# Causal attention by query tiles: scores with queries on partitions, row maxima as exp bias, probabilities turned by TensorE, V halves as one weight

## The chip, the cores and the metric

One core of a Trainium2 chip. The time is device microseconds of one execution of the whole kernel. The table below gives the runs of the kernel before and its one profiled execution.

## The reference

Four sequences of 1,024 tokens with 128 channels. A layer norm with modulation, a causal attention with 16 heads of 64 channels, an output product that is gated and added, a second layer norm, and two layers of windowed attention with an MLP. The change lies in the causal attention:

```python
q, k, v = jnp.einsum('bsx,xAnh->Abnsh', input, w)
q = q + q_bias[:, None, :]
a = jnp.einsum('bnqh,bnkh->bnqk', q, k) * h ** (-0.5)
...
a = a + relative_causal(pos_scores)
mask = jnp.tril(jnp.ones((s, s), dtype=bool))
a = jax.nn.softmax(jnp.where(mask, a, NEG_INF), axis=-1)
o = jnp.einsum('bnqk,bnkh->bqnh', a, v).reshape(b, s, n * h)
out = o @ (out_kernel * (fan_in * fan_out) ** (-0.25)) + out_bias
```

Both kernels write the positional term as further channels of q and k, so that the scores are one product. Both keep fp32 accuracy with split operands: each of two factors is a high part in fp32r and a low part, and a product is three matmuls (high by high, high by low, low by high).

## The kernel before

`add_attention` runs 64 heads (4 sequences by 16) in a hardware loop of 16 iterations. An iteration has two groups `q` of two heads `e` each. A head is 12 steps `s` (`STEPS`): query half `c` of 512 columns against key tile `j` of 128, for which only the columns from the diagonal on are computed (512, or 384, 256, 128 at the diagonal). The order is written out by hand for each engine.

Scores stand with keys on partitions and queries along the columns. The softmax needs a maximum per query before the exp, and a query is a column there. So the maxima are made apart, one head ahead: `max_piece` (L556 to L567) computes a rough product with queries on partitions, in 12 `PIECES` of up to 512 columns, VectorE reduces each (L773), TensorE turns the maxima into a row (L572), and a DMA puts the row as channel 96 into `qh` (L501), so that the score product subtracts it itself. Channels 64 to 95 are the positional ones, with a sum of two parts made by VectorE and GpSimd (L754 to L756, L858).

In step s TensorE does the scores of step s+1 (L581 to L585, two banks `st`), pieces of maxima of the next head, a projection of the next group (`project`, `PROJ_AT`), and the output product of step s-1 (`outputs`, L588 to L600): `vh` by `ph`, `vl` by `ph`, `vh` by `pl`, into `po[c]`. V's tiles hold V of head 0, a block of ones, and V of head 1; the ones make the sums of the softmax on the other 64 rows. ScalarE runs the exp twice, once to fp32 `p32` (L707), once to fp32r `ph` (L709). The low part `pl = p32 - ph` is on VectorE (L789) or, for steps 0, 2, 7 and 8, on GpSimd (L849). The sums go by DMA to a few partitions, VectorE inverts them (L794), and they come back by DMA as rows `rb`; GpSimd scales (L871). Once a group, `wo` by `ot` is accumulated into X (L607, L799).

Before the loop, the first group's ten projections run through the one bank `g0`, each waiting for its readers, then all 12 pieces of maxima and the first scores. Masks are added by a bf16 matmul with an identity as weight (L566, L585).

Of the kernel before, what the change touches and what calls it, by code (L numbers as in the profile page):

```python
# [5 lines left out]
F32 = mybir.dt.float32  # L6
F32R = mybir.dt.float32r
# [21 lines left out]

STEPS = [(c, j) for c in range(S // CH) for j in range(4 * (c + 1))]  # L30

PIECES = [(i, 0, min(P * (i + 1), CH)) for i in range(TILES)] + [(i, CH, P * (i + 1) - CH) for i in range(4, TILES)]
NS, NPC = len(STEPS), len(PIECES)

def _half(c, j):

    return max(0, P * j - CH * c)

# [18 lines left out]
def add_mod_and_weights(nc, m, i, scratch):  # L58

    with ExitStack() as ctx:  # L60
# [15 lines left out]
        masks = sb("masks32", [P, 4 * P])  # L76
# [58 lines left out]
        def _(dve):  # L135
# [21 lines left out]
            dve.tensor_copy(m.identb[:, :], m.ident[:, :])  # L157
            dve.tensor_copy(m.sel[:, :, :], sel32[:, :, :])
            dve.tensor_copy(m.masks[:, :], masks[:, 0:2 * P])
            for k in range(2):  # L160
                part = masks[:, 2 * P + P * k:3 * P + P * k].unsqueeze(1).broadcast_to([P, LH // 2, P])
                dve.tensor_copy(m.lmask[:, k, :].rearrange("p (q w) -> p q w", w=P), part)
# [134 lines left out]

def allocate_attention(nc, ctx):
# [4 lines left out]
    a.vh = [sb(f"vh{p}", [P, TILES, 3, DH], F32R) for p in range(2)]  # L304
    a.vl = [sb(f"vl{p}", [P, TILES, 3, DH], F32R) for p in range(2)]
    a.ph = sb("ph", [P, 3, CH], F32R)
    a.pl = sb("pl", [P, 3, CH], F32R)
    a.ou = [sb(f"ou{e}", [P, S]) for e in range(2)]
# [9 lines left out]
def prepare_attention(m, i):  # L318
# [3 lines left out]
    def work(nc, ctx, sem):  # L322
        tables_in, high, settled, gates = sem("tables_in"), sem("position_high"), sem("settled"), sem("gates")
        T = slice(DH, DH + FREQS)
        tk = a.ou[0]

        def sync(sp):
            sp.dma_start(tk[T, :], i["tk"]).then_inc(tables_in, 16)
            sp.dma_start(a.qa[:, :], i["qa"]).then_inc(tables_in, 16)

        def between(act, n):

            h = n - 2
            if h == 0:
                act.wait_ge(tables_in, 32)
# [3 lines left out]
        def gpsimd(pool):  # L339
            for h in range(SLOT):  # L340
                ones = pool.memset(a.kh[h][96:97, :].bitcast(F32), 1.0)

            ones.then_inc(settled, 1)
            pool.wait_ge(settled, 1)
            for p in range(2):
                pool.memset(a.vh[p][:, :, 1, :].bitcast(F32), 1.0)
                pool.memset(a.vl[p][:, :, 1, :].bitcast(F32), 0.0)
            for v in (a.vh[1], a.vl[1]):
                pool.memset(v[:, TILES - 1, 0:3:2, :].bitcast(F32), 0.0)
            pool.memset(a.ph[:, (NS - 1) % 3, :].bitcast(F32), 0.0)  # L350
            pool.memset(a.pl[:, (NS - 1) % 3, :].bitcast(F32), 0.0)
            pool.memset(a.ot[:, :], 0.0)
            pool.memset(a.rb[:, :], 0.0)
            pool.memset(a.ou[1][:, :], 0.0)
            pool.memset(a.den[:, 1, :], 1.0).then_inc(settled, 1)
            pool.wait_ge(settled, 2)

            pool.wait_ge(tables_in, 32)
# [4 lines left out]
            pool.wait_ge(settled, 3)  # L363
# [14 lines left out]
def add_attention(nc, m, i, scratch, dinv):  # L378

    ITERS = PAIRS // 2 * B
    PREP = 10  # L390
    with ExitStack() as ctx:
# [4 lines left out]

        a = m.att
        kh, kl, vh, vl, ph, pl, ou, den, rb, ot, qa, gate = (
            a.kh, a.kl, a.vh, a.vl, a.ph, a.pl, a.ou, a.den, a.rb, a.ot, a.qa, a.gate)
        qh = [sb(f"qh{h}", [P, S], F32R) for h in range(SLOT)]  # L400
        ql = [sb(f"ql{h}", [P, S], F32R) for h in range(SLOT)]
# [3 lines left out]
        qt = sb("qt", [P, 2, CH])  # L405
        vt = sb("vt", [P, S])
        p32 = sb("p32", [P, 3, CH])
        mxp = sb("mxp", [P, 2, NPC])
        mrow = sb("mrow", [TILES, 2, P], F32R)
        rcp = sb("rcp", [P, 2, TILES])  # L410
        st = [ps(f"st{k}") for k in range(2)]
        sm = [ps(f"sm{k}") for k in range(2)]
# [1223 lines left out]
```

## Time and profile before

| what | us |
|---|---|
| three runs, median (lowest to highest) | 2583.1 (2582.83 to 2586.84) |
| the profiled execution, its time | 2586.31 |
| its span from first to last instruction | 2584.5 |
| TensorE busy, matmuls (share of the span) | 2298.2 (89%) |
| VectorE busy | 2006.8 (78%) |
| ScalarE busy | 1633.3 (63%) |
| GpSimd busy | 1213.9 (47%) |
| mean granted TensorE clock | 0.949 |

The attention takes the span from some 80 us to some 1,570 us, its loop from 127.7 to 1,552 us. The two layers and the layer norms are the rest.
### The profile page before, as it was taken

The numbers are of one execution on the slowest core, as the hardware profiler recorded it, in microseconds if no ns is written. First come the engines' busy times: TensorE is split into PE (matmuls) and PEld (weight loads), VectorE is DVE, ScalarE is ACT, GpSimd is POOL, SyncE is SP. The second block draws the span as 40 slices with busy tenths as digits, with TensorE's granted clock in tenths as the row PEclk, the third lists the DMA queues.
The fourth block names the chain that finished last, engine by engine and source line by source line (L and its number), as shares of the span: only waits on it lengthen the run. The fifth ranks groups of instructions, "written<-read, shape, count | busy, mean of one in ns | idle before, by whom it ended". The sixth has DMA issues, their size and how long they took to land. (4 is left out here: it accounts for less than half of the span.)

```text
span 2584.5 us, 50243 instructions
## 1 busy us (share of the span) xinstructions
PE 2298.2 (89%) x14809; PEld 1737.5 (67%) x14875; DVE 2006.8 (78%) x3295; ACT 1633.3 (63%) x3896; POOL 1213.9 (47%) x903
## 2 busy tenths in 40 slices
PE   5599999999999999999999994788888878988877
PEld 2277777777777777777777771566665456766634
DVE  4488888888888888888888885787776567787755
ACT  2266666666666666666666661688886348888832
POOL 2255555555555555555555553344443124444410
PEclk9599999999999999999999996899999889899979
DMA  4000000000000000000000002011110001011100
GB/s 158 27 19 23 19 30 23 30 23 30 23 30 22 31 22 20 29 23 30 23 30 23 30 23 90 21 26 26 26 24 20 0 13 29 21 28 24 24 5 32
DMA packets 53093, 74.18 MB, mean 29 GB/s; under 512 B 24426, under 2 KB 31516, under 8 KB 52484
## 3 DMA queue, kind: packets, MB, share of 16 engines
q1 hardware_dynamic: 53060, 73.78, 9.7%
q8 instruction: 16, 0.26, 0.0%
q14 instruction: 17, 0.14, 0.0%
HBM read 48.32 MB, written 6.55 MB: 21 GB/s over the span
## 5 line engine op out<-in xcount | busy, mean ns | idle before, releaser
L707 ACT ACTIVATE p<-st 128x512 f32<-128x512 f32 (+3 forms) x769 | 377.1, 490 | 469.5 <-PE st L585 383.1
L773 DVE TENSOR_REDUCE mxp<-sm 128x1 f32<-128x512 f32 (+3 forms) x780 | 405.0, 550 | 120.2 <-PE sm L566 98.3
L849 POOL TENSOR_TENSOR pl<-p,ph 128x512 fp32r<-128x512 f32 (+1 forms) x256 | 294.2, 1149 | 348.3 <-ACT ph L709 326.3
L789 DVE TENSOR_TENSOR pl<-p,ph 128x512 fp32r<-128x512 f32 (+3 forms) x512 | 420.6, 838 | 18.1 <-ACT ph L709 15.9
L709 ACT ACTIVATE ph<-st 128x512 fp32r<-128x512 f32 (+3 forms) x769 | 373.4, 486 | 0.0
L1361 POOL TENSOR_TENSOR pb_l<-pb_l,rs_l 128x512 f32<-128x512 f32 x128 | 158.8, 1240 | 369.1 <-DVE rs_l L1309 369.1
L597 PE MATMUL po<-ph,vh 128*128 128x512 f32 (+3 forms) x769 | 312.2, 406 | 0.0
L600 PE MATMUL po<-pl,vh 128*128 128x512 f32 (+3 forms) x769 | 273.5, 356 | 9.7 <-DVE pl L789 9.7
L864 POOL TENSOR_TENSOR ql<-qf,qh 96x512 fp32r<-96x512 f32 x132 | 183.3, 1389 | 206.0 <-ACT qh L698 206.0
L563 PE MATMUL sm<-kh,qh 96*128 96x512 f32 (+3 forms) x780 | 271.9, 399 | 1.1 <-DVE mxp L773 1.1
L581 PE MATMUL st<-qh,kh 97*128 97x512 f32 (+3 forms) x769 | 267.9, 348 | 2.9 <-DMA qh<-mrow 2.9
L582 PE MATMUL st<-ql,kh 96*128 96x512 f32 (+3 forms) x769 | 268.6, 349 | 0.0
L583 PE MATMUL st<-qh,kl 96*128 96x512 f32 (+3 forms) x769 | 266.9, 347 | 0.0
L598 PE MATMUL po<-ph,vl 128*128 128x512 f32 (+3 forms) x769 | 265.1, 345 | 0.0
L1191 ACT ACTIVATE pb_l<-s_ps_l,nm_l,r_l 128x128 f32<-128x128 f32 x512 | 226.9, 459 | 0.0
L858 POOL TENSOR_TENSOR qf<-qf,qt 32x512 f32<-32x512 f32 x132 | 180.7, 1369 | 98.1 <-DVE qf L756 83.7
L600 PEld LDWEIGHTS po<-pl,vh 128*128 128x128 f32 x769 | 145.2, 189 | 48.4 <-DVE pl L789 30.1
L598 PEld LDWEIGHTS po<-ph,vl 128*128 128x128 f32 x769 | 146.3, 190 | 32.6 <-issue 15.3
L597 PEld LDWEIGHTS po<-ph,vh 128*128 128x128 f32 x769 | 147.9, 192 | 29.4 <-issue 15.3
L871 POOL TENSOR_TENSOR ot<-ou,rb 64x1024 f32<-64x1024 f32 x65 | 155.1, 2386 | 21.8 <-POOL pl L849 11.1
L563 PEld LDWEIGHTS sm<-kh,qh 96*128 96x128 f32 x780 | 154.2, 199 | 15.6 <-DVE mxp L773 3.7
L1092 PE MATMUL s_ps_l<-kT_l,qT_l 64*64 64x128 f32 x2112 | 151.0, 284 | 14.1 <-issue 10.8
(186 smaller groups left out, 5568.8 us busy)
## 6 DMA issues: line engine op xcount, KB each, us to landing
vs_l<-v_l SPq DMA_DIRECT2D x140, 128.0 KB, 2.3
wts<-split_weights SPq DMA_DIRECT2D x34, 512.0 KB, 3.4
rb<-denominators SPq DMA_DIRECT2D x64, 256.0 KB, 3.4
split_weights<-whl SPq DMA_DIRECT2D x2, 2048.0 KB, 7.0
wo<-in_wo_dram SPq DMA_DIRECT2D x34, 64.0 KB, 1.7
X<-in_xT_dram SPq DMA_DIRECT2D x1, 2048.0 KB
tab_of<-in_rot_dram SPq DMA_DIRECT2D x2, 1024.0 KB
out_dram<-X SPq DMA_DIRECT2D x4, 512.0 KB
```

What stands on the lines that cost most here:

```text
L563: mm = pe.matmul(out[:, 0:w], qh[slot][0:96, P * t:P * t + P], kh[slot][0:96, k0:k0 + w], start=True, stop=not diag)
L581: pe.matmul(out[:, 0:w], kh[slot][0:97, k], qh[slot][0:97, x], start=True, stop=False)
L582: pe.matmul(out[:, 0:w], kh[slot][0:96, k], ql[slot][0:96, x], start=False, stop=False)
L583: mm = pe.matmul(out[:, 0:w], kl[slot][0:96, k], qh[slot][0:96, x], start=False, stop=j < 4 * c)
L597: pe.matmul(out, hi, ph[:, s % 3, 0:w], start=(j == 0), stop=False)
L598: pe.matmul(out, lo, ph[:, s % 3, 0:w], start=False, stop=False)
L600: pe.matmul(out, hi, pl[:, s % 3, 0:w], start=False, stop=(j == 4 * c + 3)).then_inc(pv_done, 1)
L707: act.activation(p32[:, s % 3, 0:w], st[s % 2][:, 0:w], ACT.Exp)
L709: act.activation(ph[:, s % 3, 0:w], st[s % 2][:, 0:w], ACT.Exp).then_inc(pt_ready, 1)
L773: dve.tensor_reduce(mxp[:, par, p:p + 1], sm[p % 2][:, 0:PIECES[p][2]], AX.X, ALU.max).then_inc(mx_done, 1)
L789: dve.tensor_tensor(pl[:, s % 3, 0:w], p32[:, s % 3, 0:w], ph[:, s % 3, 0:w].bitcast(F32), ALU.subtract)\
L849: pool.tensor_tensor(pl[:, s % 3, 0:w], p32[:, s % 3, 0:w], ph[:, s % 3, 0:w].bitcast(F32), ALU.subtract)\
```

## The change

The attention is rewritten. A head is now eight stages `x`, one for each tile of 128 queries, in the order `ORDER` (tiles 6, 0, 7, 1, 4, 2, 5, 3), with queries on partitions and keys along the columns (128 to 1,024 of them, up to the diagonal).

- `scores`: three matmuls per up to 512 keys into one of two score banks, then a mask matmul with fp32r identity (`identr`, `nat`).
- VectorE reduces the tile's maximum, negated, from the score bank (`maximum`). ScalarE runs one exp per tile with this as bias, writes fp32 `p32`, and sums the row into `den` (`accum_out`). The separate product for the maxima, their turn, the DMA of the maxima, the ones in V and the DMA of the sums go.
- `turn`: TensorE turns `p32` in blocks of 128x128, up to four to a bank of three (`TURNS`, 12 groups, 36 blocks a head). ScalarE copies a group to `ph`, VectorE writes `pl` as the bank less `ph`; both buffers hold two query tiles side by side.
- `outputs`: for a pair of tiles, each key tile has V's high half and low half side by side as one weight of 128 columns, with `ph` and `pl` as moving operands of 256 (or 128) columns. The upper 64 rows of `po` are V's high half, the lower V's low half. ScalarE takes both out (`take_out`), GpSimd adds them (`combine`).
- The positional part is 64 channels wide, so VectorE's projection of q is one instruction and GpSimd's sum goes. GpSimd keeps the low part of q and the scaling.
- The inverted sums are written by single elements to DRAM (`"(t p) -> p t"`) and read back as rows.
- All projections and the output product go through one bank `g0` (`USES`), four uses of q, two each of k, v, turned v and output product for two heads.

```diff
-STEPS = [(c, j) for c in range(S // CH) for j in range(4 * (c + 1))]
-PIECES = [(i, 0, min(P * (i + 1), CH)) for i in range(TILES)] + [(i, CH, P * (i + 1) - CH) for i in range(4, TILES)]
+ORDER = [6, 0, 7, 1, 4, 2, 5, 3]
+TURNS = [(x, j, min(j + 4, ORDER[x] + 1)) for x in range(TILES) for j in range(0, ORDER[x] + 1, 4)]
...
+    USES = [[(1, "q", 1), (2, "k", 0), (3, "q", 0), (5, "k", 1), (6, "v", 0), (7, "vt", 0)],
+            [(1, "q", 1), (2, "o", 0), (3, "q", 0), (5, "o", 1), (6, "v", 1), (7, "vt", 1)]]
+    QH_AT, OUT_AT = (2, 4), {0: (1, 2), 1: (1, 3), 4: (0, 0), 5: (0, 1)}
+    LAST_TURN = [5, 6, 11, 12]
...
+        sc = [ps("scA", (P, S)), ps("scB")]
+        turned = [ps(f"turned{k}") for k in range(3)]
+        po, g0 = ps("po"), ps("g0")
...
+            def scores(x, qs, ks):
+                t = ORDER[x]
+                rows = slice(P * t, P * t + P)
+                for k0 in range(0, P * (t + 1), CH):
+                    k = slice(k0, min(k0 + CH, P * (t + 1)))
+                    mm = three(sc[x % 2][:, k], qh[qs][:, rows], ql[qs][:, rows], kh[ks][:, k], kl[ks][:, k],
+                               k.stop < rows.stop)
+                mm = pe.matmul(sc[x % 2][:, rows], m.identr[:, :], m.nat[:, :], start=False, stop=True)
+            def turn(n, x):
+                for p in turns(x):
+                    _, j0, j1 = TURNS[p]
+                    pe.wait_ge(pl_ready, NTURN * n + p + 1)
+                    for j in range(j0, j1):
+                        mm = pe.transpose(turned[p % 3][:, P * (j - j0):P * (j - j0) + P], p32[x % 2][:, P * j:P * j + P],
+                                          m.ident[:, :])
+            def outputs(n, k, e, q):
+                pe.wait_ge(pl_ready, NTURN * n + 3 + LAST_TURN[k])
+                pe.wait_ge(out_taken, 4 * n + k + 3)
+                for j in range(tile + 2):
+                    cols = slice(0 if j <= tile else P, 2 * P)
+                    w = v[q][:, j, e, :, :].rearrange("p a d -> p (a d)")
+                    pe.matmul(po[:, cols], w, ph[buf][:, j, cols], start=(j == 0), stop=False)
+                    mm = pe.matmul(po[:, cols], w, pl[buf][:, j, cols], start=False, stop=(j == tile + 1))
...
+                        for x in range(TILES):
+                            pe.wait_ge(exp_done, TILES * n + x + 1)
+                            if x < TILES - 2:
+                                scores(x + 2, e, 2 * q + e)
...
+                            if x in OUT_AT:
+                                outputs(n - back, k, (e + back) % 2, q if back == 0 or e == 1 else 1 - q)
+                            turn(n, x)
+                            for k, what, c in uses(e, x):
+                                g0_emptied(last, lc, g if last == "o" else g + 1)
...
+            def exp(n, x, e):
+                act.wait_ge(mx_ready, TILES * n + x + 1)
+                act.activation(p32[x % 2][:, 0:w], sc[x % 2][:, 0:w], ACT.Exp, bias=nm[:, x % 4:x % 4 + 1],
+                               accum_out=den[:, e, ORDER[x]:ORDER[x] + 1]).then_inc(exp_done, 1)
...
+                        for x in range(TILES):
+                            exp(n, x + 1, e)
+                            if x in OUT_AT:
+                                take_out(n - back, k, (e + back) % 2)
+                            high_part(n, x)
+                            if x in QH_AT:
+                                q_high(2 * n + 3 - c, c, 1 - e)
+                            for k, what, c in uses(e, x):
+                                use(NU * g + NF + k, what, c, 1 - q, 0)
...
+                        for x in range(TILES):
+                            maximum(n + (x + 2) // TILES, (x + 2) % TILES)
+                            if x == 0:
+                                reciprocal(n - 1, 1 - e)
+                            low_part(n, x)
+                            for k, what, c in uses(e, x):
+                                use(count, what, c, 0, 1 - q, later, None, n + 1, g + 1)
```

The order on TensorE before, step 2 of an even head (scores `st`, rough product for the maxima `sm`, projection into `g`, output product `po`):

```order
L581 MATMUL st<-qh,kh 128x128
L582 MATMUL st<-ql,kh 128x128
L583 MATMUL st<-qh,kl 128x128
L585 MATMUL st<-masks,identb 128x128
L560 REGISTER_ALU
L563 MATMUL sm<-kh,qh 128x512
L597 MATMUL po<-ph,vh 128x384
L598 MATMUL po<-ph,vl 128x384
L599 ISA
L600 MATMUL po<-pl,vh 128x384
```

And now, the end of stage 2 and stage 3 of an even head (the k projection, the scores of tile 2, the turn of tile 1, the q projection):

```order
L472 MATMUL g<-HH,wts 128x512
L473 REGISTER_ALU
L473 MATMUL g<-HL,wts 128x512
L474 MATMUL g<-HH,wts 128x512
L552 REGISTER_ALU
L472 MATMUL scB<-kh,qh 128x384
L473 MATMUL scB<-kl,qh 128x384
L474 MATMUL scB<-kh,ql 128x384
L511 MATMUL scB<-nat,identr 128x128
L518 REGISTER_ALU
L520 MATMUL turned<-ident,p32B 128x128 x2
```

Two projections into the one bank now have a short stage between them, and every stage starts behind the wait for its exp.

The order on ScalarE before, in steps of an even head (two exps of one bank, a high part of q):

```order
L707 ACTIVATE p<-st 128x512
L709 ACTIVATE ph<-st 128x512
L697 ISA
L698 ACTIVATE qh<-qf 96x512
L704 REGISTER_ALU
L706 REGISTER_ALU
L707 ACTIVATE p<-st 128x512
L709 ACTIVATE ph<-st 128x512
```

And now, from the copies of tile 7 (stage 2) to the exp of tile 4 (stage 3), even head:

```order
L628 ACTIVATE phA<-turned 128x4x128
L627 REGISTER_ALU
L628 ACTIVATE phA<-turned 128x4x128
L615 ISA
L616 ACTIVATE qh<-qf 128x512
L602 ISA
L605 ACTIVATE kh<-g 64x512 x2
L620 REGISTER_ALU
L621 ACTIVATE p32A,den<-scA,nm 128x640
```

The exp that the next stage of TensorE waits for stands behind the copies, q's high half and the two copies of k.

## Rows read from the trace of the kernel before

**Rows 1.** Busy times in the loop: window, PE, PEld, DVE, ACT, POOL, granted clock, DMA.
```profile
200.00:1500.00 1300.00, 1278.74 (x6966) 1010.25 (x6965) 1110.53 (x1816) 851.27 (x1874) 732.31 (x528) 1.00 0.08 26
```
**Rows 2.** Timeline of TensorE before the loop and at its end: start, duration, instruction.
```profile
103.65 0.80 PE L528 MATMUL g<-HH,wts 128*128 128x512 f32 x1 [1.63 <-DVE qf L756]
104.24 0.63 PE L529 MATMUL g<-HL,wts 128*128 128x512 f32 x1
104.67 0.63 PE L530 MATMUL g<-HH,wts 128*128 128x512 f32 x1
...
112.37 0.46 PE L563 MATMUL sm<-kh,qh 96*128 96x128 f32 x1
...
127.71 0.52 PE L581 MATMUL st<-qh,kh 97*128 97x384 f32 x1
...
1551.86 0.27 PE L600 MATMUL po<-pl,vh 128*128 128x128 f32 x1
```
**Rows 3.** Timeline of TensorE, 816 to 820 us, spacing of matmuls.
```profile
816.03 0.28 PE L582 MATMUL st<-ql,kh 96*128 96x128 f32 x1
816.14 0.28 PE L583 MATMUL st<-qh,kl 96*128 96x128 f32 x1
...
819.09 0.39 PE L530 MATMUL g<-HH,wts 128*128 x1
819.32 0.28 PE L597 MATMUL po<-ph,vh 128*128 128x256 f32 x1
819.43 0.28 PE L598 MATMUL po<-ph,vl 128*128 128x256 f32 x1
```
**Rows 4.** Timeline of all engines, 832 to 842 us: output product, turns of V, hops.
```profile
832.30 1.08 PE L607 MATMUL g<-ot,wo 128*128 128x512 f32 x2
833.46 0.40 PE L598 MATMUL po<-ph,vl 128*128 128x512 f32 x1
834.67 0.42 PE L563 MATMUL sm<-kh,qh 96*128 96x384 f32 x1
834.98 0.60 ACT L707 ACTIVATE p<-st 128x512 f32<-128x512 f32 x1 [1.69 <-PE st L585]
835.36 0.61 PE L548 MATMUL g<-ident,vt 128*128 128x128 f32 x4
836.04 0.39 PE L598 MATMUL po<-ph,vl 128*128 128x512 f32 x1
840.57 0.60 ACT L691 ACTIVATE vh<-g 128x512 fp32r<-128x512 f32 x1
841.20 0.69 DVE L768 TENSOR_TENSOR vl<-g,vh 128x512 fp32r<-128x512 f32 x1 [0.46 <-ACT vh L691]
```
**Rows 5.** Groups of ScalarE by form, in the loop and in the layers (L1191).
```profile
L709 ACT ACTIVATE ph<-st 128x512 fp32r<-128x512 f32 x352 | 208.1, 591 | 0.0
L709 ACT ACTIVATE ph<-st 128x128 fp32r<-128x128 f32 x117 | 31.8, 272 | 0.0
L1191 ACT ACTIVATE pb_l<-s_ps_l,nm_l,r_l 128x128 f32<-128x128 f32 x512 | 226.9, 459 | 0.0
L1191 ACT ACTIVATION_READ_ACCUMULATOR pb_l<-s_ps_l,nm_l,r_l 128x1 f32 x512 | 106.1, 207 | 0.0
```
**Rows 6.** Groups of VectorE by form, 200 to 1,500 us.
```profile
L773 DVE TENSOR_REDUCE mxp<-sm 128x1 f32<-128x512 f32 x353 | 235.4, 681 | 19.8 <-PE sm L563 19.8
L789 DVE TENSOR_TENSOR pl<-p,ph 128x384 fp32r<-128x384 f32 x117 | 179.1, 1531 | 8.6 <-ACT ph L709 6.7
L761 DVE SCALAR_TENSOR_TENSOR kl<-g,kh 64x512 fp32r<-64x512 f32 x116 | 79.5, 686 | 6.3 <-ACT kh L686 4.2
L773 DVE TENSOR_REDUCE mxp<-sm 128x1 f32<-128x128 f32 x117 | 33.4, 285 | 39.0 <-PE sm L566 39.0
```
**Rows 7.** Busy times of a stretch in the first layer, columns as in rows 1.
```profile
1925.00:1950.00 25.00, 21.39 (x233) 17.22 (x235) 18.96 (x37) 21.11 (x58) 14.12 (x12) 1.00 0.12 27
```
**Rows 8.** A group of turns in the layers, TensorE.
```profile
L1101 PE MATMUL ta_ps_l<-ident,pb_l 128*128 128x128 f32 x256 | 42.6, 290 | 71.1 <-POOL pb_l L1361 71.1
```

More of the change, by code:

```diff
@@ new lines, in add_attention, with uses, turns, block_of @@
+        summed, ot_ready = sem("ot_summed"), sem("ot_ready")
+        block = ctx.enter_context(nc.Block())
+        def uses(e, x):
+            before = sum(map(len, USES[:e]))
+            return [(before + k, what, c) for k, (at, what, c) in enumerate(USES[e]) if at == x]
+        def turns(x):
+            return [p for p in range(NTURN) if TURNS[p][0] == x]
+        def block_of(buf, x, j0, j1):
+            half = P * (ORDER[x] % 2)
+            return buf[x % 2][:, j0:j1, half:half + P]
@@ L602, in product @@
-            def product(c, p, g, use):
-                pe.wait_ge(g1_read, use)
-                if c == 0:
-                    pe.wait_ge(ot_ready, 2 * g + 3)
-                pe.matmul(g1[:, :], wo[p][:, :], ot[:, CH * c:CH * c + CH], start=True, stop=True).then_inc(g1_ready, 1)
-            pe.wait_ge(w_in[0], 16)
-            for n in range(PREP):
-                project(n, 0, 0, 0, first=True)
-            pe.wait_ge(qh_ready, 4)
-            pe.wait_ge(kh_ready, 4)
-            for p in range(NPC):
-                max_piece(p, 0, 0, first=True)
@@ L619, in _ @@
+            pe.wait_ge(w_in[0], 16)
+            for k, (what, c) in enumerate(FIRST):
+                if k:
+                    last, lc = FIRST[k - 1]
+                    g0_emptied(last, lc, 2 if last == "q" else 0)
+                use(what, c, 0, 0, 0)
+            pe.wait_ge(ql_ready, 2)
             pe.wait_ge(kl_ready, 4)
-            pe.wait_ge(mrow_in, 16)
             scores(0, 0, 0)
-            pe.matmul(po[1][:, :], vl[1][:, TILES - 1, 0:2, :].rearrange("p a d -> p (a d)"), ph[:, (NS - 1) % 3, :], start=True, stop=False)
+            scores(1, 0, 0)
@@ L723, in _ @@
+            for k, (what, c) in enumerate(FIRST):
+                use(k, what, c, 0, 0)
+                if what == "q":
+                    q_high(1 - c, c, 0)
+            exp(0, 0, 0)
             with act.Fori(0, ITERS) as it:
@@ L802, in _ @@
-            for n in range(PREP):
-                project(n, 0, 0, 0, first=True)
-            for p in range(NPC):
-                max_piece(p, 0, 0)
-            join_max(0, 0)
-            max_rows(0, 0, 0)
+            for k, (what, c) in enumerate(FIRST):
+                use(k, what, c, 0, 0, 0, 0, 0, 0)
+            maximum(0, 0)
+            maximum(0, 1)
             with dve.Fori(0, ITERS) as it:
```

547 lines of the change are left out of this document (201 added, 346 removed).

## The prediction

> **What bounds the kernel now.** I first read the busy shares of the long attention stretch [rows 1]. TensorE is busy 1,278.7 of 1,300 us at full clock, VectorE 1,110.5, ScalarE 851.3, GpSimd 732.3. So TensorE's own work sets the pace there, and the reader should see that it has next to no waits to give away. The loop over the 64 heads starts at 127.71 us and its last output product is at 1551.86 us [rows 2], so a head costs (1,552 - 127.7) / 64 = **22.25 us**. Outside this loop the change touches only what leads into it. The time of this stage therefore is 64 times the period of a head, and the question is what the new period is: TensorE's work, or a chain through other engines.
>
> A busy time of a matmul is not its price, since neighbours overlap. The price is the spacing of starts [rows 3]: 0.23 us at 512 columns (819.09 to 819.32), 0.11 at 256 (819.32 to 819.43, I take 0.115), 0.11 at 128 (816.03 to 816.14, I take 0.115). So below 256 columns a matmul gets no cheaper; for 384 I take the middle, 0.175. Four transposes with what follows them cost 0.45 (835.36 to 836.04, less 0.23 for the 512-column matmul behind them), and the fp32 output product 0.93 (832.30 to 833.46, less 0.23) [rows 4]. Three matmuls of 512 columns, one projection, cost 0.70.
>
> **TensorE's own work, old against new, per head.** Gone: the 12 matmuls of the maxima (six of 512, two each of 384, 256, 128: 6 x 0.23 + 2 x 0.175 + 4 x 0.115 = 2.2 us), their 8 masks (8 x 0.115 = 0.9), the turn of the maxima (0.1). The three score products stay in number and width (3 x 2.2 = 6.6) with 8 masks (0.9). The output products go from 3 x 2.2 = 6.6 to 40 matmuls (32 of 256, 8 of 128 columns) x 0.115 = 4.6: two products with V's halves side by side as one weight in place of three. New are 36 transposes of 128x128 in 12 groups, 0.10 each and 0.05 a group, 4.2. Projections (2.8), the turning of V (0.45) and the output product (0.93) stay. Net: -2.2 - 0.9 - 0.1 - 2.0 + 4.2 = -1.0. Summed by stage of the new loop (x = 0 to 7; an even head has two K projections where an odd one has two output products) I get 3.71, 2.25, 2.76, 1.60, 3.64, 2.32, 2.75, 1.36 = 20.4 for even heads, and 20.85 for odd ones (stage 2 is 2.99, stage 5 2.55); 20.6 in the mean.
>
> **The other engines, per head.** ScalarE: an exp of one tile has a bias per row now, and a sum. The row with two such operands and 128 columns is 0.459, the plain one 0.272 [rows 5], so one operand costs 0.09; a further 128 columns cost (0.591 - 0.272) / 3 = 0.107. An exp of tile t takes 0.36 + 0.107t: 5.9 us for eight, and eight reads of the sum, 0.21 long but half overlapped, 0.8. Copying the turned blocks takes some 5.2, taking the results out (eight of 64 x 256, 0.28 behind one another) 2.2, projections 3.0: **17 us**, against 14.7 before (851.3 / 58 heads). VectorE: a maximum is 0.285 + 0.133t [rows 6], 6.0 for eight; 12 low parts from PSUM at 0.69 for 512 columns (as the kl row, PSUM and one SBUF operand), about 6.3; projections and the rest 4.3: **16.6**, against 19.1. The low parts of before had both operands in SBUF, and the 384-column form beside GpSimd's low part has a mean of 1.53 us, twice the 0.69 of the wider kl row. The Trainium skill ("SBUF — State Buffer", its part on the shared port pair) says that a VectorE instruction with two SBUF inputs blocks against GpSimd's reads and one with a single SBUF input does not. By that rule the new low parts keep the 0.69, as the kl row does with GpSimd busy; were they stretched like the old ones, two of them would lengthen the chain of stage 3 by 1.7 us. GpSimd loses four low parts and two sums a head and gains one addition: under the 12.6 of before (732.3 / 58).
>
> So no engine is over 20.6 by itself, and a perfectly overlapped head would save 1.65 us. It won't be perfect. In the old order TensorE had a separate place for the maxima, one head ahead. Now a tile goes scores (TensorE), maximum (VectorE), exp (ScalarE), turn (TensorE), copy (ScalarE), low part (VectorE), with only two score banks, and each stage of TensorE begins with a wait for the exp of that stage, which ScalarE issues behind the copies and the projection of the stage before. **The waits, walked out** with a hop TensorE to ScalarE of 0.30 from the end of issue (the mask's successor starts at 834.67, the exp at 834.98), and 0.05 from ScalarE to VectorE (841.17 to 841.20) and for the other hops [rows 4]:
> - Stage 7, every head. The v projection ends stage 6. Then 0.30 hop, 0.49 copy to vt, 1.00 exp of tile 6, 0.10 for hop and sum: the next head begins 1.9 after, where TensorE has 1.36 of work. Wait **0.55**.
> - Stage 3, even heads. Group 2 of tile 7 is turned 0.70 before the stage begins (the k projection lies between). Hop 0.30, copy 0.60, high half of q 0.50, two kh copies 1.10: 1.7 into the stage. Then the second kl 0.75 and a hop: q's projection, which needs the same bank, starts at 2.55 and ends at 3.25, against 1.60 of own work. Wait **1.65**. Odd heads: low part of tile 7 until 0.9, the output product added at 1.65, q's projection ends at 2.45: wait **0.85**.
> - Stage 6, even heads: the second k projection's kh copies come behind an exp, a result and a copy (done at 1.9), kl at 2.65, v's projection ends at 3.5 against 2.75. Wait **0.75**. Odd heads: none.
> - Stage 5: copy, q's high half and exp of tile 5 end at 2.4 against 2.32. **0.1**.
> Elsewhere the walk gives TensorE's own work as the longest. Mean of even and odd: 0.55 + 1.25 + 0.38 + 0.1 = 2.3. The same prices put before's head at 21.5 where it took 22.25, so something small is missed at each wait; 0.37 of that is idle time ((1,300 - 1,278.7) / 58) [rows 1]. I add 0.3. **New period 20.6 + 2.3 + 0.3 = 23.2**, and 64 x (23.2 - 22.25) = **+61 us**.
>
> **Before the loop** [rows 2]. The 15.3 us from the first maximum (112.37) to the loop go, and two of ten projections (each 1.63 idle and 1.45 of matmuls at the low clock, 3.1). Added: two tiles' scores at 0.43 for 512 columns, 3.3, and the first maximum and exp with hops, 2.7. That is -21.5 + 6.0 = **-15.5**. Behind the loop: the read of the sums by DMA goes, an addition on GpSimd comes; I take nothing, with 3 us to either side. The memsets are of like size (11,264 against some 10,000 columns): nothing. Longer runs of waits may cost clock now and then; nothing to 10 us.
>
> **Sum**: 2,586.3 (the profiled execution: its span of 2,584.5 and 1.8 around it) + 61 - 15.5 = 2,631.8. The median of the runs is 3.2 under this execution, so I say 2,630.
>
> **Unknown prices.** A transpose lies between 0.10 and the 0.115 of a matmul of 128 columns: +0 to 0.5 us a head, mostly beside waits; taken low. How soon a wait's release gets TensorE going: 0 to 0.25 at each of eight stages, the source of the range upward. The output of the reciprocals in single elements of 4 bytes (1,024 of them) is not in the trace. GpSimd's scaling waits for it, but not before the second ql, about 16 us after the reciprocal, so any landing up to some 10 us is hidden; taken as hidden.
>
> **Rivals.** (1) *TensorE stays the bound*: the waits shrink below 1.2 us because ScalarE and VectorE run ahead, as they did before (idle 0.37 a head). Period 20.6 + 0.7 = 21.3, 64 x -0.95 - 15.5 = -76: **2,510**. The side changes at a period of 22.5. For it: both other engines have 4 us spare. Against: the waits above are latencies, not load. Chance 0.25, with what lies between. (2) *Every stage pays*: eight releases at 0.2 more, 24.8: 64 x 2.55 - 15.5 = +148: **2,734**. Chance 0.22 from 2,665 up. (3) *The clock falls*: in the layers, where a tile has four groups of turns and a wait of 1.1 us before one of them (71.1 / 64), the granted clock is 1.00 with TensorE busy 21.4 of 25 us [rows 7, 8]. If the level of 1.2 GHz held in the whole stage, at 0.43 for 0.23 the own work would be 38 us: about +1,000, **3,600**. Chance 0.03. The Trainium skill ("TensorE: Matmul & The Clock Gate", part 4) says that a PE transpose does not count as busy for the clock; by that a fifth of the new work would count as idle, which speaks against this change. The layers' row speaks against a fall. (4) *The scattered reciprocals take over 20 us a head* and the queue sets the period: 30 us would give +480, **3,070**. Chance 0.02. The forecast keeps 0.48, with its own range of 2,600 to 2,665.
>
> **Numbers.** A measurement here tells 0.2% (5 us) from nothing. Faster 0.22 (rival 1 but for its edge), within 0.2% 0.05, slower 0.73. The range runs to 2,515 and 2,735: outside lie a quarter of rival 1, a third of rival 2, and rivals 3 and 4.
>
> **What would show it.** In the new profile: starts of TensorE in stage 3 of even heads 3.2 us apart from those of stage 4, waiting for kl; a wait of half a microsecond for the exp of tile 6 at each head's start; 36 transposes a head at 0.10 to 0.12; 256-column outputs at 0.115; VectorE's low parts at 0.69 and none stretched; ScalarE near 17 and VectorE near 16.6 a head; TensorE busy about 90%, at clock 1.00; the loop some 20 us earlier. Wrong if the period is under 22.5, or if TensorE waits longest somewhere that isn't in the list.

## The result and the profile after

The changed kernel takes 2,680.4 us (median of 4 runs, 2,679.2 to 2,682.0) where the kernel before, on the same chip, takes 2,583.4 (2,582.8 to 2,586.8): a ratio of 1.037, 95% interval 1.0355 to 1.0391, **97 us slower**. The forecast was 2,630, that is 47 us slower: the right sign, but half the size. The time lies outside the forecast's own range of 2,600 to 2,665, in the part above it to which the text gave 0.22 and for which it had another mechanism ("every stage pays"). The profiled execution takes 2,682.0 us, its span 2,680.2.

First the window of the loop, which answers to [rows 1] and has its columns (window, PE, PEld, DVE, ACT, POOL, granted clock, DMA share, GB/s):

```profile
200.00:1500.00 1300.00, 1175.91 (x7524) 987.88 (x7525) 861.28 (x1471) 947.08 (x2290) 397.50 (x218) 1.00 0.11 24
```
TensorE is busy 90%, ScalarE 73, VectorE 66. No engine is full; the granted clock is 1.00 as before. Then TensorE's waits in this window (engine, line, releaser: idle us in total, times, longest):

```profile
PE g L472 <- DVE kl L683: 57.0, 54, 1.3
PE scA L472 <- ACT p32A L621: 37.0, 112, 0.4
PE g L472 <- DVE X L695: 20.8, 55, 0.6
PE g L472 <- DVE qf L677: 4.3, 14, 0.3
PE g L472 <- issue: 4.3, 13, 0.3
```
There are 54.4 heads in it, so TensorE is idle 2.3 us a head, all at two places: before a projection, whose one bank must be emptied (86 us), and at a stage's first score product, for the exponential of that stage (37 us). Before the change it was 0.37. This 2.3 is not the 2.3 of the forecast. The profile counts idle time from the end of a record, and a record runs on past the price of its work; the forecast's wait is the length of a stage less TensorE's own work in it. At a head's start, for instance,

```profile
825.22 0.50 PE L472 MATMUL scA<-kh,qh 128*128 128x512 f32 x1 [0.33 <-ACT p32A L621]
```
shows 0.33 idle where the stage before is 1.84 long with 1.36 of own work, 0.48. Measured the forecast's way, all the waits of a head are 23.9 - 20.6 = 3.3 us.

The loop starts and ends here (TensorE's timeline; this answers to [rows 2]):

```profile
108.11 0.79 PE L472 MATMUL scA<-kh,qh 128*128 128x512 f32 x1 [1.46 <-ACT p32A L621]
...
1636.35 0.36 PE L532 MATMUL po<-phA,vhl 128*128 128x256 f32 x1
```
The second row is the first output product behind the loop, where the 64th head ends; two pairs of output tiles are still computed from there on, up to 1,640 us. In the kernel before the last output product of all stands at the loop's end, 1551.86 [rows 2]. From start to end the loop takes 1,528.2 us, 23.88 a head, where it took 1,424.1, 22.25 a head: **+104.1 us**. The part ahead of the loop is 19.6 us shorter (127.71 to 108.11). Behind the loop SyncE's timeline is

```profile
1638.81 0.38 SPq L445 DMA_DIRECT2D denominators<-rcp  x1
1647.36 0.46 SPq L448 DMA_DIRECT2D rb<-denominators  x1
1661.47 0.34 SPq L818 DMA_DIRECT2D w<-in_wqkv_dram  x1
```
The reciprocals' write takes 8.55 us until the next issue. The loads for the layers start 25.1 us behind the loop; in the kernel before they started 17.7 behind it (1,569.5 against 1,551.9; the write there took 1.43). That is +7.5. The layers and the rest have 3.7 us more, which I did not follow up. In sum 104.1 - 19.6 + 7.5 + 3.7 = 95.7, the difference of the spans.

The single prices, groups by form in the same window (busy us, mean ns, idle before):

```profile
L638 ACT ACTIVATE ol<-po 64x256 f32<-64x256 f32 x219 | 83.3, 380 | 2.6
L638 ACT ACTIVATE oh<-po 64x256 f32<-64x256 f32 x219 | 82.0, 375 | 242.1 <-PE po L533 240.6
L621 ACT ACTIVATE p32A<-scA,nm 128x1024 f32<-128x1024 f32 x55 | 61.6, 1120 | 0.0
L621 ACT ACTIVATION_READ_ACCUMULATOR p32A<-scA,nm 128x1 f32 x218 | 44.9, 206 | 0.0
```
```profile
L709 DVE TENSOR_TENSOR plA<-turned,phA 128x512 fp32r<-128x512 f32 x272 | 181.6, 684 | 214.5 <-ACT phA L628 214.5
L703 DVE TENSOR_REDUCE nm<-scA 128x1 f32<-128x1024 f32 x55 | 67.3, 1224 | 0.1
```
The low parts from PSUM take 0.68 us at 512 columns, and none of their forms is stretched: the 0.69 taken from the kl row held. GpSimd is busy 397.5 of the 1,300 us beside them. So the Trainium skill's rule in "SBUF — State Buffer", its part on the shared port pair (an instruction with a single SBUF input is not held up by GpSimd), agrees with this trace. An exponential takes 1.12 us at 1,024 columns (forecast 1.11), a maximum 1.22 (1.22). **But a result's copy takes 0.38 and the next starts 0.39 after it, where the sum had 0.28.**

What that does in stage 5 of an odd head, ScalarE's timeline (start, duration):

```profile
817.02 0.38 ACT L638 ACTIVATE oh<-po 64x256 f32<-64x256 f32 x1 [2.99 <-PE po L533]
817.40 0.38 ACT L638 ACTIVATE ol<-po 64x256 f32<-64x256 f32 x1
817.81 0.77 ACT L628 ACTIVATE phA<-turned 128x512 fp32r<-128x512 f32 x2
818.46 0.63 ACT L616 ACTIVATE qh<-qf 128x512 fp32r<-128x512 f32 x1
818.98 0.90 ACT L621 ACTIVATE p32A<-scA,nm 128x768 f32<-128x768 f32 x1
819.77 0.21 ACT L621 ACTIVATION_READ_ACCUMULATOR p32A<-scA,nm 128x1 f32 x1
```
and TensorE's beside it:

```profile
816.62 0.28 PE L533 MATMUL po<-plA,vhl 128*128 128x128 f32 x1
816.74 0.73 PE L520 MATMUL turned<-ident,p32A 128*128 128x128 f32 x5
817.23 0.48 PE L472 MATMUL scB<-kh,qh 128*128 128x512 f32 x1
...
820.20 0.49 PE L472 MATMUL scA<-kh,qh 128*128 128x512 f32 x1 [0.29 <-ACT p32A L621]
```
The output product of stage 4 ends at 816.9; the two copies, the turned blocks, q's high half, the exponential and the read of its sum follow without a gap until 819.98, and TensorE goes on at 820.20. The stage is 2.97 us long; its own work ends at 819.9. So each tenth of a microsecond on ScalarE here is one on the path.

### The profile page after: what moved, and what is told of

It is laid out like the page before. It is cut to its first block and busy times, and to the rows that moved or that the text cites. A ratio compares the mean times of both kernels' runs of the same rounds, so it can differ in the third digit from the quotient of the medians.

```text
span 2680.2 us, 50633 instructions
## 1 busy us (share of the span) xinstructions
PE 2288.8 (85%) x16087; PEld 1794.6 (67%) x16087; DVE 1796.8 (67%) x3022; ACT 1814.3 (68%) x4537; POOL 874.4 (33%) x571
## 5 line engine op out<-in xcount | busy, mean ns | idle before, releaser
L709 DVE TENSOR_TENSOR plA<-turned,phA 128x512 fp32r<-128x512 f32 (+3 forms) x512 | 277.1, 582 | 252.8 <-ACT phA L628 252.8
L703 DVE TENSOR_REDUCE nm<-scA 128x1 f32<-128x896 f32 (+3 forms) x257 | 262.2, 1020 | 30.5 <-PE scA L511 28.9
L628 ACT ACTIVATE phA<-turned 128x512 fp32r<-128x512 f32 (+3 forms) x512 | 237.1, 515 | 39.7 <-PE turned L520 36.4
L621 ACT ACTIVATE p32A<-scA,nm 128x896 f32<-128x896 f32 (+3 forms) x257 | 245.5, 955 | 2.4 <-DVE nm L703 1.6
L472 PE MATMUL scA<-kh,qh 128*128 128x512 f32 (+3 forms) x514 | 201.5, 392 | 44.5 <-ACT p32A L621 44.3
L520 PE MATMUL turned<-ident,p32A 128*128 128x128 f32 x1664 | 228.3, 275 | 0.0
L532 PE MATMUL po<-phA,vhl 128*128 128x256 f32 (+1 forms) x902 | 220.5, 282 | 0.0
L533 PE MATMUL po<-plA,vhl 128*128 128x256 f32 (+1 forms) x902 | 213.3, 282 | 0.0
L474 PE MATMUL scA<-kh,ql 128*128 128x512 f32 (+3 forms) x514 | 185.0, 360 | 0.0
L473 PE MATMUL scA<-kl,qh 128*128 128x512 f32 (+3 forms) x514 | 184.6, 359 | 0.0
```

The costliest lines, as they stand in the source:

```text
L472: pe.matmul(out, w_hi, x_hi, start=True, stop=False)
L473: pe.matmul(out, w_hi, x_lo, start=False, stop=False)
L474: return pe.matmul(out, w_lo, x_hi, start=False, stop=stop)
L520: mm = pe.transpose(turned[p % 3][:, P * (j - j0):P * (j - j0) + P], p32[x % 2][:, P * j:P * j + P], m.ident[:, :])
L532: pe.matmul(po[:, cols], w, ph[buf][:, j, cols], start=(j == 0), stop=False)
L533: mm = pe.matmul(po[:, cols], w, pl[buf][:, j, cols], start=False, stop=(j == tile + 1))
```

## The experiments

Gains are told against the changed kernel, as differences of the ratios to the kernel before times 2,583 us; each has some 7 us of uncertainty. "Stage lengths" are mean spacings of the stages' first score matmuls in the stretch of 300 to 800 us.

**1. Without the row sums.**
```diff
-                act.activation(p32[x % 2][:, 0:w], sc[x % 2][:, 0:w], ACT.Exp, bias=nm[:, x % 4:x % 4 + 1],
-                               accum_out=den[:, e, ORDER[x]:ORDER[x] + 1]).then_inc(exp_done, 1)
+                act.activation(p32[x % 2][:, 0:w], sc[x % 2][:, 0:w], ACT.Exp, bias=nm[:, x % 4:x % 4 + 1]).then_inc(exp_done, 1)
```

> The changed kernel without the row sums: the exponentials have no accumulated sum (eight reads of 206 ns a head go from ScalarE), and the denominators are the constant 1. Left out: the softmax denominators. Theory (the 0.68 us a head over the forecast come from ScalarE's chain in the stages that wait, where TensorE goes on only behind the read): four to six stages a head wait for an exponential or for a copy behind one, each gains 0.1 to 0.2 us, so 0.6 us a head, 2,640 us (ratio 1.022). Rival (TensorE's own work and its waits for VectorE set the stages): under 0.15 us a head, 2,672 to 2,682.

Measured 2,666.0 us, ratio 1.031 (1.0293 to 1.0327): 16 us less, 0.25 a head. It lies between the two. The stages 1, 5 and 7 are 0.09 shorter each, the others are as they were: only where TensorE waits for an exponential does its read count.

**2. Two banks for the projections.**
```diff
-        turned = [ps(f"turned{k}") for k in range(3)]
-        po, g0 = ps("po"), ps("g0")
+        turned = [ps(f"turned{k}") for k in range(2)]
+        po, banks = ps("po"), [ps(f"g{k}") for k in range(2)]
...
-                                _, last, lc = SEQUENCE[k - 1]
+                                _, last, lc = SEQUENCE[k - 2]
```

> The changed kernel with two PSUM banks for the projections, taken in turn, and the ring of turned probabilities cut from three banks to two. Nothing is left out. Theory (half of the waiting is for the one projection bank: 86 us of idle time of TensorE before the projections' first matmuls between 200 and 1,500 us of the changed kernel): the wait moves on to the bank's use before last; a third to two thirds of these 86 us scaled to 64 heads come back, 2,610 to 2,650. Rival (ScalarE's chain is the longest even with the bank free, or the shorter ring takes it back): 2,670 to 2,700.

Measured 2,613.3, ratio 1.0108 (1.0088 to 1.0127): 68 us less. The waits before projections are gone; TensorE's waits between 200 and 1,500 us now are

```profile
PE turned L520 <- DVE plA L712: 76.6, 136, 1.0
PE scA L472 <- ACT p32A L623: 16.6, 22, 0.9
PE scA L472 <- issue: 5.8, 7, 0.9
```
Stage 3 of odd heads went from 2.75 to 1.95, stage 6 of even ones from 3.80 to 2.89. Stage 7 of even heads got longer, 1.84 to 2.51: its turn waits about 1 us for VectorE's low part of two groups before, since the ring is shorter.

**3. One of two copies of the results left out.**
```diff
-                for rows, to in ((slice(0, DH), oh), (slice(DH, P), ol)):
+                for rows, to in ((slice(0, DH), oh),):
```

> The changed kernel with one of the two copies of each pair of output tiles left out (the half from V's low parts, 64 rows by 256), and the addition on GpSimd done with the other half twice. Left out: the low part of V in the output. Four copies of 0.38 us a head go from ScalarE, at the stages 0, 1, 4 and 5. Theory (ScalarE's chain): they lie ahead of the waits of the stages 0 to 2 and 5, 6; two to three of the four count, 0.75 to 1.1 us a head, 2,610 to 2,632. Rival (TensorE's own work is the longest in the stages with output products, and the copies are beside it): under 0.3 us a head, 2,660 to 2,682.

Measured 2,597.0, ratio 1.0043 (1.0024 to 1.0062): 85 us less, 1.33 a head of the 1.56 that four copies take. More than expected: the copies lie almost wholly on the path. Stage 2 of even heads goes from 3.37 to 2.82, stage 5 from 2.89 to 2.47, stage 6 from 3.80 to 3.27.

**4. The reciprocals in contiguous runs.**
```diff
-                sp.dma_start(dinv[e].rearrange("(t p) -> p t", p=P), rcp[:, e, :],
+                sp.dma_start(dinv[e].rearrange("(p t) -> p t", p=P), rcp[:, e, :],
```

> The changed kernel with the reciprocals of a head written out in 128 runs of 32 bytes in place of 1,024 elements of 4 bytes, so that they come back in another order. Left out: the right order of the denominators. Theory (the scattered write costs only behind the loop, where its 8.5 us are bare): about 7 us less in all, 2,672 to 2,675, and the period of a head unchanged within 0.03 us. Rival (the scattered packets hold up something in every head, or the loads of the weights): over 0.1 us a head more, below 2,667.

Measured 2,673.9, ratio 1.034 (1.0322 to 1.0357): 8 us less. Behind the loop, SyncE's timeline:

```profile
1641.21 0.33 SPq L445 DMA_DIRECT2D denominators<-rcp  x1
1642.62 0.46 SPq L448 DMA_DIRECT2D rb<-denominators  x1
1655.14 0.34 SPq L818 DMA_DIRECT2D w<-in_wqkv_dram  x1
```
The write takes 1.41 us instead of 8.55, and from it to the layers' loads it is 13.9 instead of 22.7. The stages in the loop have their old lengths within 0.04. So in the changed kernel the scattered write costs only behind the loop.

**5. Without the low part's output products.**
```diff
-                    pe.matmul(po[:, cols], w, ph[buf][:, j, cols], start=(j == 0), stop=False)
-                    mm = pe.matmul(po[:, cols], w, pl[buf][:, j, cols], start=False, stop=(j == tile + 1))
+                    mm = pe.matmul(po[:, cols], w, ph[buf][:, j, cols], start=(j == 0), stop=(j == tile + 1))
```

> The changed kernel without the output products of the probabilities' low parts: 20 matmuls a head go from TensorE (2.3 us at 0.115), the low parts are still made. Left out: the low part of the probabilities in the output. The stages 0 and 4 of the changed kernel are as long as TensorE's own work there (3.69 and 3.50 us), the others longer. Theory (each stage has its own longest member, TensorE in 0 and 4, ScalarE's chain and the bank in the rest): 0.7 to 1.2 us a head from the 1.6 that lie in the stages 0 and 4, 2,600 to 2,635. Rival (ScalarE's chain goes round the whole head and TensorE's work is beside it everywhere): under 0.3 us a head, 2,660 to 2,682.

Measured 2,589.0, ratio 1.0009 (0.9997 to 1.0022): 94 us less, 1.47 a head, more than the 1.2 expected at most. Stage 0 went from 3.69 to 2.97, stage 4 from 3.51 to 2.55, 1.68 in all, of which some 0.2 comes back in the stages 1 and 5. In these two TensorE's own work is the bound, as the walk had it; the rival falls.

**6. The second half taken out by VectorE.**
```diff
+            def take_low(n, k, e):
+                dve.wait_ge(pv_done, 4 * n + k + 3)
...
+                dve.tensor_copy(ol[DH * e:DH * e + DH, P * t:P * t + 2 * P], po[DH:P, 0:2 * P]).then_inc(low_taken, 1)
```
It stands between VectorE's maximum and its low part; the `ol` copy goes from ScalarE.

> The changed kernel with the second half of each pair of output tiles taken out of PSUM by VectorE, between its maximum and its low part, in place of ScalarE. Nothing is left out. Theory (ScalarE's 17 us are in the way where VectorE, 16.6, waits for it anyway): most of the 83 us that leaving the copies out gave come back, 2,605 to 2,640. Rival (VectorE's low parts and maxima come later by the copy and its wait for the output product): half or less, 2,645 to 2,690.

Measured 2,598.6, ratio 1.0047 (1.0031 to 1.0063): 84 us less, all of what leaving the copies out gave. TensorE's waits in the window:

```profile
PE g L472 <- DVE kl L683: 52.1, 58, 1.6
PE scA L472 <- ACT p32A L622: 20.0, 60, 0.4
PE g L472 <- DVE X L695: 16.3, 29, 0.6
```

**7. Edits 2 and 6 together.**

> Two banks for the projections and the second half of the results taken out by VectorE, together. Nothing is left out. Theory (the two waits are of different stages: the bank in 3, 6 and 7, the copies in 0 to 2 and 5): the gains add, about 1 us a head each, 2,530 to 2,570, below the kernel before (2,585). Rival (the ring of two banks for the turned blocks, whose wait for VectorE's low part is 77 us between 200 and 1,500 us, grows as VectorE does more): 2,580 to 2,620.

Measured 2,550.6, ratio 0.9861 (0.9835 to 0.9887): 132 of the 152 us that the two give singly, and below the kernel before.

**8. The same, each exponential ahead of the projection's copies.**
```diff
+                            if x < TILES - 2:
+                                exp(n, x + 2, e)
+                            else:
+                                exp(n + 1, x + 2 - TILES, 1 - e)
                             for k, what, c in uses(e, x):
```

> The same with ScalarE's exponential of a tile put at the end of the stage before, ahead of the copies of a projection. Nothing is left out. Theory (TensorE waits for the exponential that stands behind these copies, 17 us of idle time between 200 and 1,500 us with two banks): 0.2 to 0.5 us a head less than without the new order, 10 to 30 us. Rival (the copies out of the projection bank then come an exponential later, 0.4 to 1.1 us, and the wait moves there, or ScalarE waits for a maximum): no less, or up to 60 us more.

Measured 2,574.3, ratio 0.9947 (0.993 to 0.9963), 22 us more than 7: the theory fell, the rival's wait came. In the window TensorE waits for the exponential 0.4 us in all, but for V's copy 21 us:

```profile
PE turned L520 <- DVE plA L713: 48.4, 72, 1.5
PE g L493 <- ACT vt L611: 21.1, 58, 0.4
```

**9. Turn first, then the output product**, on the changed kernel, with four buffers.
```diff
-            return buf[x % 2][:, j0:j1, half:half + P]
+            return buf[x % 2 + 2 * (x // 4)][:, j0:j1, half:half + P]
...
+                            turn(n, x)
                             if x in OUT_AT:
...
+                            high_part(n, x)
                             if x in OUT_AT:
                                 back, k = OUT_AT[x]
                                 take_out(n - back, k, (e + back) % 2)
-                            high_part(n, x)
```

> The changed kernel with four buffers for the turned probabilities in place of two, one for each pair of tiles, so that in a stage TensorE turns the tile before it computes the output product, and ScalarE copies the turned blocks before it waits for that product; one projection bank, both halves taken out by ScalarE. Nothing is left out. Theory (in the stages 0, 1, 4 and 5 ScalarE stands behind its wait for the output product, 241 us of idle time before it between 200 and 1,500 us, and the copies of the turned blocks stand behind that; the 0.68 us a head that the walk missed are this delay, carried into the stages 1, 2, 5 and 6): the delay goes as it went with the half left out, 2,590 to 2,625. Rival (the amount of ScalarE's work, not its order, is what counts): the copies are as many as before, 2,665 to 2,690.

Measured 2,663.7, ratio 1.029 (1.0273 to 1.0307): 21 us less, near the rival's side. ScalarE's idle time before the results' copies fell from 241 to 102 us in the window and came back before the turned blocks, as 165 where it had been 31; TensorE got a new wait for the results' copies (16.5 us, 55 times). So removing most of ScalarE's big wait gives little: most of it was slack. That the amount of its work between two of TensorE's releases is what counts fits this and the runs 3, 6 and 12; this run alone doesn't show it, since the new wait takes part of the gain back.

**10. All three edits together.**

> Four buffers with the turn first, two projection banks, and the second half taken out by VectorE, together. Nothing is left out. Theory: with the copies ahead of the output product the wait for VectorE's low part (36 us of TensorE's idle time between 200 and 1,500 us with the other two edits) and that for the exponential (31) go in good part, and TensorE comes near its own 20.6 to 21 us a head: 2,480 to 2,530. Rival (the output product now stands between the turn and the projection, and what waits for a projection is later by it, up to 0.9 us): 2,540 to 2,580.

Measured 2,576.5, ratio 0.9966 (0.9949 to 0.9983), 27 us worse than 7, in the rival's range. Stage 1 is 3.13 and 2.73 long (2.38 and 2.26 in 7): two output products follow each other there with one bank `po`, and the second waits until VectorE has taken the first out (22 us in the window).

**11. The same, the reciprocals contiguous and read by a strided view.**
```diff
-                pool.tensor_tensor(ot[rows, :], oh[rows, :], rb[rows, :], ALU.mult).then_inc(ot_ready, 1)
+                pool.tensor_tensor(ot[rows, :].rearrange("a (t p) -> a t p", p=P), oh[rows, :].rearrange("a (t p) -> a t p", p=P),
+                                   rb[rows, :].rearrange("a (p t) -> a t p", p=P), ALU.mult).then_inc(ot_ready, 1)
```

> The same, and the reciprocals written out in 128 runs of 32 bytes and read by GpSimd's scaling through a strided view of what comes back, so that their order is right. Nothing is left out. Theory (8.5 us bare behind the loop for the scattered write): 4 to 8 us less than without it. Rival (the strided view slows GpSimd's scaling of 2.4 us, and the output's projection waits for it): no less, or more.

Measured 2,565.3, ratio 0.992 (0.9903 to 0.9937): 12 us less than 10, more than expected. GpSimd's wait for the reciprocals, 28 us in the window of 10, is gone.

**12. The results taken out 128 columns at a time**, on the changed kernel.
```diff
-                    ins = act.activation(to[DH * e:DH * e + DH, P * t:P * t + 2 * P], po[rows, 0:2 * P], ACT.Copy)
+                    ins = act.activation(to[DH * e:DH * e + DH, P * t:P * t + P], po[rows, 0:P], ACT.Copy)
```

> The changed kernel with the results taken out 128 columns at a time in place of 256: eight copies of 64 x 128 a head, on ScalarE as before. Left out: every second tile of the output. A copy of 128 columns takes 0.27 to 0.28 us where 256 columns take 0.38 (the rows of the turned blocks' copies): each copy then has the 0.28 that the forecast gave it. Theory (the chain through ScalarE was right but for this price): 8 x 0.11 = 0.88 us a head off ScalarE, of which the share that the run with the half left out gave back (1.3 of 1.56 us, 0.86) counts, 0.75 us a head, 48 us: 2,632, the forecast. Rival (the copies' share is no constant, the first fractions of each are beside other work and the missing time has another source): over 2,655.

Measured 2,631.1, ratio 1.0175 (1.0149 to 1.0202): 51 us less, 0.80 a head. The copies, by form:

```profile
L638 ACT ACTIVATE ol<-po 64x128 f32<-64x128 f32 x225 | 61.4, 273 | 2.6
L638 ACT ACTIVATE oh<-po 64x128 f32<-64x128 f32 x225 | 60.3, 268 | 251.1 <-PE po L533 246.6 <-issue 3.0
```
The two copies of a pair now start 0.28 apart, the forecast's price, and the time is the forecast's (2,630). The stages of an even head sum to 23.83, of an odd one to 22.30; the walk had 23.44 and 22.35, and 0.3 of allowance on top.

**13. Edit 7 with the contiguous reciprocals.**

> Two projection banks, the second half taken out by VectorE, and the reciprocals written out in runs of 32 bytes and read by a strided view in GpSimd's scaling. Nothing is left out. Theory: the 11 us that the strided view gave in the other order come here too, 2,536 to 2,546. Rival: none of it (the two were compared in one call, but not far beyond their spread), 2,548 to 2,556.

Measured 2,534.4, ratio 0.9802 (0.9785 to 0.9818), 15 us under 7 and just under the range. In 7 GpSimd waited for the reciprocals inside the loop, as in this row:

```profile
842.78 2.37 POOL L778 TENSOR_TENSOR ot<-oh,rb 64x1024 f32<-64x1024 f32 x1 [2.94 <-DMA rb<-denominators]
```
That wait is 62 us in the window of 7, 1.0 in the changed kernel and none in 13, although the strided view makes the scaling longer (3.03 us against 2.38). Of the stages, 5 of odd heads went from 2.80 to 2.58 and the others kept their lengths within 0.03; how GpSimd's wait reaches that stage was not followed.

**14. The same, the high half of q by GpSimd.**
```diff
-                act.activation(qh[qs][:, CH * c:CH * c + CH], qf[:, 1 - c, :], ACT.Copy).then_inc(qh_ready, 1)
...
+                pool.tensor_tensor(qh[qs][:, x], qf[:, 1 - c, :], a.zero[:, :].broadcast_to([P, CH]), ALU.add).then_inc(qh_ready, 1)
```

> The same, with the high half of q made by GpSimd (an addition of zero with the rounding of its output) in place of ScalarE: two copies of 128 x 512, 0.63 us each, go from ScalarE. Nothing is left out. Theory (each microsecond that leaves ScalarE's chain in the stages 2 and 4 counts as the copies of the results did): 0.4 to 1.0 us a head less, 2,475 to 2,515. Rival (GpSimd takes 1.3 to 2.5 us for each, ahead of its own low half, and the low half of q or the scaling comes late): 2,545 or more.

Measured 2,523.5, ratio 0.9753 (0.9737 to 0.9769): 13 us less than 13 by the ratios, 0.2 a head, half of the least expected. Stage 3 of even heads went from 2.72 to 2.38 and stage 5 of odd ones from 2.58 to 2.41, but stage 6 of odd ones from 2.87 to 3.06. GpSimd takes 1.04 us for a high half where ScalarE took 0.63, ahead of the low half, so the run doesn't tell what 1.26 us off ScalarE are worth by themselves. TensorE is busy 1,235 of 1,300 us. This is the best version, **2.5% under the kernel before**.

## Why the prediction was half right

- **The bound, the own work, the clock: right.** Stages 0 and 4, where the walk had TensorE alone, measure 3.69 and 3.51 (forecast 3.71 and 3.64), and run 5 shows that they follow TensorE's work. The granted clock stayed 1.00 with 36 transposes a head, so the rival of a falling clock did not come. The Trainium skill ("TensorE: Matmul & The Clock Gate", part 4) says that a PE transpose does not count as busy for the clock; no run here tells whether the transposes were counted.
- **The places of the waits: right but for some.** Stage 7 is 1.84 long (forecast 1.91), stage 3 3.09 in even heads (3.25) and 2.75 in odd ones (2.45), stage 6 3.80 in even heads (3.50). TensorE waits longest for kl, as said.
- **The step that failed: the term for ScalarE's copies of the results.** The text took 0.28 us each "behind one another", 2.2 a head. Measured they last 0.375 and 0.380 and start 0.39 apart, 3.1 a head; [rows 5] gave the duration, since 0.272 at 128 columns and 0.591 at 512 make 0.378 at 256. Two rows make 0.28, and the text doesn't say which it took. One is the 0.272 of 128 columns, half the width. The other is the spacing of 256 columns in the kernel before, where a record of 128 partitions overlaps the next by 0.1, as in the first two of these rows:

```profile
821.80 0.39 ACT L707 ACTIVATE p<-st 128x256 f32<-128x256 f32 x1
822.08 0.38 ACT L709 ACTIVATE ph<-st 128x256 fp32r<-128x256 f32 x1
812.20 1.21 ACT L686 ACTIVATE kh<-g 64x512 fp32r<-64x512 f32 x2 [0.25 <-PE g L530]
```
  The results' copies have 64 partitions, and the next instruction does not overlap them: 0.38 long, the next starts at 0.38 to 0.41 (817.02, 817.40, 817.81 above). The third row, also of the kernel before, shows the same for kh: two copies of 64 partitions, 0.59 each, take 1.21, where the walk had 1.10. Why 64 partitions do this no run shows. Eight times 0.11 are 0.88 us a head too few on ScalarE. Run 3 shows that 85% of such time counts, and run 12, which sets the spacing to 0.28, takes 0.80 us a head away, where the miss is 0.68 (23.88 against 23.2, 43 us). The stages that this term lengthens are those where "elsewhere the walk gives TensorE's own work" or nearly: stage 2 of even heads (2.76 forecast, 3.37 measured, 3.12 in run 12), stage 5 (2.42, 2.89, 2.67), stage 6 of odd heads (2.75, 3.19, 2.98).
- **The places where the walk is off even so.** With the copies at 0.28 (run 12) the sum is the forecast's, the stages are not. Stage 2 of even heads is 0.36 over the walk, stage 3 of odd heads 0.30 (2.75), stage 5 of even heads 0.25, stage 6 of odd heads 0.23; stage 2 of odd heads is 0.45 under it (2.54 against 2.99), stage 3 of even heads 0.16 and stage 4 0.13. These cancel to 0.18 a head, and the allowance of 0.3 covers that: that run 12 meets the forecast within 1 us is luck of the sum. In stage 5 the walk's 2.4 (by its own terms: hop 0.30, copy 0.60, q's high half 0.50, exponential 0.90, and 0.10) has no copy of a result in it, though these end 0.55 into the stage; so there the text missed their place and not only their price. In stage 2 of even heads it had no wait for the bank at all. The k projection follows q's in one bank, and q's is emptied by VectorE (qf), which comes behind the low part of tile 0, its copy, and the copies of the results:

```profile
831.67 0.38 ACT L638 ACTIVATE ol<-po 64x256 f32<-64x256 f32 x1
832.08 0.28 ACT L628 ACTIVATE phB<-turned 128x128 fp32r<-128x128 f32 x1
832.38 0.29 DVE L709 TENSOR_TENSOR plB<-turned,phB 128x128 fp32r<-128x128 f32 x1 [1.08 <-ACT phB L628]
832.70 0.75 DVE L677 SCALAR_TENSOR_TENSOR qf<-g,bias,qa 128x512 f32<-128x512 f32 x1
833.90 0.49 PE L472 MATMUL g<-HH,wts 128*128 x1 [0.33 <-issue]
```
  The projection starts 0.34 after qf's end in the mean, in the changed kernel as in run 12, and in run 12 both are 0.24 earlier in the stage. The other projections that wait start 0.05 after what frees the bank; where the further 0.3 comes from stays open.
- **The rivals.** That ScalarE and VectorE would run ahead and TensorE stay the bound fell: 2.3 us of waits a head, 6 times those of before. "Every stage pays" fell too: stages 0 and 4 pay nothing.
- **Before the loop** -15.5 was forecast, -19.6 measured; I did not take apart which term was 4 us off.
- **Behind the loop** the text took nothing, within 3 us; it was +7.5. The scattered write was priced only where it is hidden, and the one reciprocal that no work covers was forgotten: 8.55 us against 1.43. Run 4 gives it back (1.41 there, and 8 us of the time).
- **The scattered write in the loop, taken as hidden up to 10 us: right, by little.** From its issue to the next it takes 11.2 us, and the broadcast lands some 4 to 5 later:

```profile
805.30 0.38 SPq L445 DMA_DIRECT2D denominators<-rcp  x1
816.49 0.47 SPq L448 DMA_DIRECT2D rb<-denominators  x1
```
  Together that is the 16 us of cover. In the faster run 7 it is over it.

The sum with the loop (43 more than forecast) and the other parts as measured: 2,631.8 + 43 + 7.5 - 4.1 + 3.7 = 2,682, the profiled execution's time.

## What to carry to other kernels

Price each operation at its own width and partitions, and take the spacing from a pair of the same kind: an overlap seen between other instructions may not be there. Above all this holds for one that is issued eight times in a chain, where 0.1 us came to 50 us, as much as the whole forecast change. And compare the forecast stage by stage, since a right sum can hide misses that cancel. When no engine is full, the question for each microsecond of an engine is which of the other engines' releases it stands before; moving half the copies to an engine that had slack was worth 84 us, and putting them in another order 21 or less than nothing. And a transfer that is hidden inside a loop is bare once behind it, and appears inside when the loop gets faster.

## What the runs showed of the hardware

- A write of 1,024 elements of 4 bytes takes 8.5 us alone and 11.2 beside the loop; the same 4 KB in 128 runs of 32 bytes 1.41.
- GpSimd's product of 64 x 1,024 takes 3.03 us with one input read at a stride of 32 bytes, 2.38 with all of them contiguous.
- ScalarE's exponential with a row sum ends with a read of 0.21 us that starts 0.1 before the exponential's end, and where TensorE waited for it, it went on 0.14 (the stages 0 and 2) to 0.31 us (stage 6 of odd heads) after the exponential's end; without the sum the waiting stages are 0.09 shorter, less than half of the read.
- In the changed kernel and the one before, a ScalarE copy of 64 partitions is not overlapped by the next instruction (64x256: 0.38 long, the next 0.39 after its start; 64x512: 0.59 and 0.61), while 128 partitions followed by 128 are by 0.1 (128x256: 0.38 and 0.28; 128x512: 0.60 and 0.49). In run 7 a turned block follows the 64x256 copy and starts up to 0.04 before its end.
